# VectorE instead of GpSimd saves the carried states of a selective scan

## The diff under test

In even stages VectorE waits for its own third scan of a state and then writes the three last columns to `carry` by an elementwise maximum of the columns with themselves; this instruction signals `carry_saved`. GpSimd no longer copies them and only waits for that signal.

```diff
                                 dve.tensor_tensor_scan(h, a, b_in, first, ALU.mult, ALU.add).then_inc(scan_done, 1)
+                                if kh % NH == 0 and d == DT - 1:
+                                    end = hb[:, nn, :, 0:1] if backwards else hb[:, nn, :, HALF - 1:HALF]
+                                    end = end.rearrange("p d o -> p (d o)")
+                                    dve.wait_ge(scan_done, FREE_A + gs + 1)
+                                    dve.tensor_tensor(carry[:, bass.ds(i * STEPS + nn * DT, DT)], end, end, ALU.max).then_inc(carry_saved, 1)
...
                     for kh in range(KH):
-                        _, _, _, backwards = stage(kh)
                         with pool.Fori(0, BODIES // 2) as pair:
...
                                     if kh % NH == 0:
-
-                                        last = hb[:, nn, :, 0:1] if backwards else hb[:, nn, :, HALF - 1:HALF]
-                                        pool.tensor_copy(carry[:, bass.ds(i * STEPS + nn * DT, DT)],
-                                                         last.rearrange("p d o -> p (d o)")).then_inc(carry_saved, 1)
-
                                         pool.wait_ge(carry_saved, it * (K * N) + kh // NH * N + i * BODY + nn + 1)
```

## The program it belongs to

```python
def ssm_scan(u, delta, A, Bs, Cs):
    ...
    h0 = jnp.zeros(u.shape[:3] + (A.shape[-1],), u.dtype)

    def step(h, inp):
        u_t, d_t, B_t, C_t = inp
        h = jnp.exp(d_t[..., None] * A) * h + (d_t * u_t)[..., None] * B_t[:, :, None, :]
        return (h, jnp.einsum('bkdn,bkn->bkd', h, C_t))
    _, ys = lax.scan(step, h0, (uL, dL, BL, CL))
    return jnp.moveaxis(ys, 0, -1)
```

## Where the time went without the edit

| what | value |
|---|---|
| median of 3 runs | 28227.9 us (28214.59 to 28266.55) |
| the profiled execution | 28305.69 us, its span 28303.8 us |
| TensorE busy | 24389.1 us (86%) |
| VectorE busy | 23150.0 us (82%) |
| ScalarE busy | 19980.7 us (71%) |
| GpSimd busy | 19280.5 us (68%) |
| GpSimd copies to `carry`, L1040 | 2304, mean 190 ns, 437.6 us |
| GpSimd products with C, L1044 | 4608, mean 3454 ns, 15892.4 us |
| VectorE scans from zero, L863 | 3456 of 1203 ns and 3456 of 1202 ns on average |

### Profiler output for the unedited kernel

How to read it: one execution, slowest core, us unless ns; L and a number is a source line. 1 busy time by engine, 2 the same in 40 slices (tenths; PEclk the granted TensorE clock), 3 DMA queues, 4 the chain that set the end, 5 groups by cost and what they waited for, 6 DMA issues and landing times.

```text
span 28303.8 us, 379548 instructions
## 1 busy us (share of the span) xinstructions
PE 24389.1 (86%) x77112; PEld 11777.3 (42%) x77112; DVE 23150.0 (82%) x20304; ACT 19980.7 (71%) x34928; POOL 19280.5 (68%) x9940
## 2 busy tenths in 40 slices
PE   8888888888888888888888888888888888888888
PEld 4444444444444444444444444444444444444444
DVE  8888888888888888888888888888888888888888
ACT  7777676766777666666777776767767777666766
POOL 7666666666766666666776666666667666666666
PEclk9999999999999999999999999999999999999999
DMA  2222222222222222222222222222222222222222
GB/s 81 69 69 69 69 70 69 70 69 66 81 71 69 69 69 69 69 70 69 66 81 70 69 69 69 70 69 70 69 65 82 70 69 70 69 69 70 69 69 65
DMA packets 1021206, 1983.30 MB, mean 70 GB/s; under 512 B 114832, under 2 KB 114960, under 8 KB 1014032
## 3 DMA queue, kind: packets, MB, share of 16 engines
q1 hardware_dynamic: 1019408, 1962.36, 22.9%
HBM read 1939.88 MB, written 22.02 MB: 69 GB/s over the span
## 4 chain that ended last, share of the span: by engine, by line
PE 28%; DVE 22%; issue 22%; POOL 13%; ACT 11%; DVEq 1%; POOLq 1%; ACTq 0%; DMA 0%; SPq 0%
PE ps L389 13%; DVE hb L863 11%; POOL hb L1044 10%; PE ps L305 8%; DVE hb L843 5%; DVE y L808 4%; PE ps L382 3%; ACT scaled L634 3%; POOL work L1010 2%; ACT a_side L663 2%; ACT y L612 2%; ACT ps L663 1%; PE ps L295 1%; PE ps L337 1%; PE ps L289 1%
## 5 line engine op out<-in xcount | busy, mean ns | idle before, releaser
L1044 POOL TENSOR_TENSOR hb<-hb,crep 128x1536 f32<-128x1536 f32 x4608 | 15892.4, 3454 | 1677.0 <-DVE hb L863 1474.3
L389 PE MATMUL ps<-hb,cst 128*128 128x512 f32 x27648 | 13749.6, 636 | 1869.8 <-POOL hb L1044 1408.9
L389 PEld LDWEIGHTS ps<-hb,cst 128*128 128x128 f32 x27648 | 5166.2, 200 | 7453.0 <-issue 5453.2
L663 ACT ACTIVATE ps<-work,a_neg 128x512 f32<-128x512 f32 x6912 | 4726.5, 684 | 3389.1 <-DVE hb L863 3325.8
L634 ACT ACTIVATE scaled<-xnr,bt 128x384 f32<-128x384 f32 x9216 | 5474.8, 606 | 0.0
L1040 POOL COPY carry<-hb 128x3 f32 x2304 | 437.6, 190 | 6938.3 <-DVE hb L863 6933.2
L663 ACT ACTIVATE a_side<-work,a_neg 128x512 f32<-128x512 f32 x6912 | 4848.9, 714 | 0.0
L863 DVE TENSOR_TENSOR_SCAN hb<-a_side,carry,ps 128x512 f32<-128x512 f32 x3456 | 4214.0, 1261 | 682.7 <-PE ps L382 675.4
L382 PE MATMUL ps<-cst,scaled 128*128 128x128 f32 x27648 | 4038.5, 283 | 784.9 <-DVE hb L863 698.7
L863 DVE TENSOR_TENSOR_SCAN hb<-a_side,ps 128x512 f32<-128x512 f32 x3456 | 4013.0, 1203 | 822.7 <-PE ps L382 785.2
L382 PEld LDWEIGHTS ps<-cst,scaled 128*128 128x128 f32 x27648 | 3225.7, 144 | 2753.6 <-issue 1246.2
(11 more groups left out here) (118 smaller groups left out, 18169.0 us busy)
## 6 DMA issues: line engine op xcount, KB each, us to landing
crep<-rows_bc SPq DMA_DIRECT2D x4608, 256.0 KB, 3.2
brep<-rows_bc SPq DMA_DIRECT2D x2304, 256.0 KB, 3.3
wout<-w_out SPq DMA_DIRECT2D x36, 1641.0 KB, 7.1
wscan<-w_scan SPq DMA_DIRECT2D x36, 870.0 KB, 4.5
win<-w_in SPq DMA_DIRECT2D x36, 785.0 KB, 4.9
rows_bc<-xd SPq DMA_DIRECT2D x144, 128.0 KB, 2.0
x<-x_in SPq DMA_DIRECT2D x4, 768.0 KB, 5.7
out<-x SPq DMA_DIRECT2D x4, 768.0 KB, 4.4
```

Source lines behind the costliest of these rows:

```text
L389: mm = pe.matmul(ps[:, Y0 + d, :], ident, hb[:, m, d, :], start=start, stop=stop)
L663: nc.scalar.activation(to, delta(kh)[:, s % DT, :], ACT.Exp, scale=a_neg[:, bass.ds(k * N * DT + i * STEPS + s, 1)]).then_inc(exp_done, 1)
L1044: pool.tensor_tensor(hb[:, nn, :, :], hb[:, nn, :, :], spread_c(crep, nn), ALU.mult)\
```

## On the chip

The kernel now needs 3.7% more time.

The changed kernel takes 29271.25 us (median of 5 runs, 29238.51 to 29292.6) against 28214.59 us of the kernel before: the ratio is 1.0368, with a 95% interval of 1.0356 to 1.038 (the two medians alone give 1.0375). That is 1,057 us more, ten times the forecast 104 us and outside the range.

The account below looks back on a forecast made before the run. VectorE was to bound the even-stage body: 17.38 us plus 1.24 us for four waits and copies gives 18.62 us, 0.18 us above before; over 576 bodies 104 us more, so 28,335 us, range 28,150 to 28,530 us.

Parts of the forecast that it names:

- the forecast 104 us: Whole kernel: 0.18 us more in each of 576 four-state bodies of the stages that start a scan from zero.
- the duration of the copy: VectorE's inserted copy in stages scanning from zero: about 0.17 us each, as a 96x2 tiny instruction takes.
- the wait for VectorE's own scan: Before each inserted copy on VectorE: 0.14 us, as where an operand's address comes from a register.
- lost overlap: Between neighbouring VectorE instructions at each inserted copy: 0.08 us lost, as a scan starts before its predecessor ends.
- VectorE's 1.06 us of idle time: Before the second state's first scan, waiting for a TensorE turn: all VectorE can spare in an 18.44 us body.
- 1.24 us for the four waits and copies: Added to VectorE per body: four times 0.31 us, bringing its need from 17.38 to 18.62 us.
- The limit: In bodies of stages scanning from zero: VectorE becomes the limit at 18.62 us, 0.18 us above the earlier body.
- the loop that made VectorE wait 1.06 us in a body: Second state's scans through GpSimd's work and TensorE's accumulation to the turn: falls to some 18.15 us.
- Slower: Sign for the whole kernel: slower by 0.4%; chance of slower by over 0.2% was 0.58.

## Looking back

### Why the prediction was wrong

The main cause: VectorE's new copy takes a maximum of a tile with itself, so it has two operands in SBUF, and in these traces such an instruction stands until the GpSimd instruction that is running has ended. In the changed kernel two of the four copies of a body (one pass of the loop over four states, in the stages that scan from zero) last 0.89 and 1.32 us instead of 0.16 us, each to the end of GpSimd's instruction; all 1,117 copies longer than 0.2 us end within 29 ns behind one. With the same copy written as a reduction with one SBUF operand, everything else unchanged, all 2,304 copies lasted 0.16 us and the kernel took 28643.4 us, not 29271.3 us: 1.3% above the kernel before, not 3.7%. So about two thirds of the loss is the second operand; the rest is the wait and the copy itself. With a two-operand instruction alone added to the kernel before, without a wait and on tiles nobody else uses, the kernel took 29313.1 us; with a one-operand instruction in its place, 28196.2 us. Run beside these, the kernel before took 28278.3 us.

The Trainium skill, in "SBUF — State Buffer", section "Who interferes with whom", says that a VectorE instruction with two SBUF inputs contends with a GpSimd instruction that reads SBUF, and its section "Summary: rules for kernel authors" that the one issued later waits until the first is done. The trace agrees where VectorE comes second: the additional two-operand instruction took 2.76 us beside a GpSimd product of 3.44 us and ended with it, and the one-operand form took 0.13 us beside such a product of 3.46 us. That GpSimd waits where it comes second is shown by no run here.

Point by point:

- The step that failed is the duration of the copy. It was taken as 0.17 us from a tiny instruction of the last layer, which reads one tile while GpSimd stands idle. In its place of use the copy measured 574 ns on average: 0.16 us for the first and second state, 0.89 us for the third and 1.07 us for the fourth. The prediction looked at the size of the instruction and not at where its operands lie and what GpSimd does at that moment.
- The second term that was mis-sized is the wait for VectorE's own scan. It was taken as 0.14 us each time, with 0.08 us of lost overlap. With the wait alone in the kernel before, the gaps were 0.19, 0.32, 0.61 and 0.30 us in a body, 1.42 us together, and the kernel took 0.75% longer. VectorE's 1.06 us of idle time were thus used up by the waits alone: a body needed 17.38 us without that idle time and took 19.13 us with the waits. The longest gap is where the loop ends: a likely reason is that the queue prepares the next pass only behind the wait, but no run took that apart.
- A sum by bodies: 18.44 us before, 19.13 us with the wait, 19.67 us with wait and one-operand copy, 20.80 us with the two-operand copy. So the wait costs 0.69 us, the copy 0.54 us, the second operand 1.13 us, about half of the whole in such a body. On top of the 17.38 us the prediction put 1.24 us for the four waits and copies; in the changed kernel they took 3.42 us. The two copies were held for some 1.9 us beyond 0.16 us each (0.73 and 1.16 us); part of that covers the gaps of 0.15 and 0.44 us that stood behind the short copies.
- The 2.36 us of this body times 576 bodies would be 1,359 us; the mean of all 576, from the first scan of a body to that of the next, rose by 2.16 us (18.86 to 21.02), or 1,242 us, but the profiled spans differ by 970 us. Some is given back in the odd stages, which scan on from the carried states: the idle time in front of those of their scans that wait for TensorE's transposes fell from 682.7 to 340.8 us in all. With the wait alone, where GpSimd still makes its copies, it had already fallen to 413.0 us. So the copies that GpSimd no longer makes are not the main reason, and what shortens the odd stages stays open. As most of this comes with the wait already, the second operand has about half of the loss within a body but two thirds of it in the whole time.
- The limit moved as forecast: before, GpSimd's copies and products lay on the loop that made VectorE wait 1.06 us in a body; after, that wait is gone and GpSimd waits for VectorE. In the chain that ended last GpSimd's share fell from 13% to 3% and VectorE's rose from 22% to 34%. Slower was right as the sign, and without the hold it would have been right too, but even then the loss, 365 us, is three and a half times the forecast.

### What to carry to other kernels

Before a small instruction goes to VectorE beside a busy GpSimd, count its SBUF operands; the same tile named twice counted as two here. With two, reckon with the rest of GpSimd's running instruction, here up to 2.78 us; with one (a reduction over an axis of length one copies just as well) it took 0.13 to 0.16 us. Price a wait of an engine for its own last result in the place where it stands, not by a pair found elsewhere: at a loop's end it cost 0.61 us. And take a tiny instruction's duration from a stretch where the other engines do what they will do beside it.

### What the runs showed of the hardware

The hold was seen in one direction only. In the changed kernel GpSimd's pair of products takes 6.96 to 7.04 us where VectorE's held copy falls into it, and mostly 6.82 to 6.90 us with the one-operand copy, but that is the wait for the signal `carry_saved`: the second product begins 0.08 us after the copy's end, as the products of the first and second state do behind their short copies. With the two-operand instruction for whose end nobody waits, the distance between the two products was 0.21 us, as in the kernel before.

With a one-operand instruction of VectorE added for nothing to the kernel before, the time was 0.3% lower (ratio 0.9968, 0.9955 to 0.998). The median of the kernel before itself moved by 0.2% between two sets of runs (28214.59 and 28278.27 us), so it is not shown how much of this the instruction does. VectorE's idle time in front of the turned scans of even stages fell from 822.7 to 711.7 us, and of odd stages from 682.7 to 572.6 us. A body of the even stages took no less time on average (18.86 and 18.89 us); the gain lies in the first body of the odd stages (22.95 to 22.18 us). Its cause stays open; nothing was run on it.
